# Cross-attention stack on one core: two moves at the kernel's start and one at its end

### What is the reference?

```python
def _L0_xattn_ref(hidden_states, encoder_hidden_states, mask_A, mask_B, Wq, Wk, Wv, Wo, bo, token_indices_A, token_indices_B):
    residual = hidden_states
    q = hidden_states @ Wq
    k = encoder_hidden_states @ Wk
    v = encoder_hidden_states @ Wv
    ...
    logits = jnp.einsum('bhqd,bhkd->bhqk', q, k) * scale
    suppress_A_in = 1.0 - mask_A
    suppress_B_in = 1.0 - mask_B
    col_bias = jnp.zeros((HW, T), logits.dtype)
    col_bias = col_bias.at[:, token_indices_A].set((-SUPPRESS * suppress_A_in)[:, None])
    col_bias = col_bias.at[:, token_indices_B].set((-SUPPRESS * suppress_B_in)[:, None])
    logits = logits + col_bias[None, None, :, :]
    probs = jax.nn.softmax(logits, axis=-1)
    out = jnp.einsum('bhqk,bhkd->bhqd', probs, v)
    ...
    out = out @ Wo + bo
    return out + residual
```

### What does the change do?

Three edits. The read-back `cross` of units 123 and 124 moves one slot earlier in the queue of SyncE, in front of the following `write`; that of unit 125 keeps its place behind the last `write`, with unit 124's now out of its way. The scratch `mask`, `iota_f` and a new `ours` move from the buffer of v to the PSUM bank `ps_o`, and the small step on `tok_f` moves from `make_rows` to `start_rows`. The bias product, which stood behind all pieces of slot 0 in PE's list, now stands in front of the first of them, the piece v(0, 0).

```diff
         rows_sb = v_sb[0:ROWS, 0, 0, 0:T + 4]
-        iota_f = v_sb[0:ROWS, 0, 1, 0:T]
         own, of_b = v_sb[0:ROWS, 0, 2, 0:T], v_sb[0:ROWS, 0, 3, 0:T]
...
+        mask, iota_f, ours = (ps_o[0][0:ROWS, i * T:(i + 1) * T] for i in range(3))
...
                     write(n - TLAG - 1)
-                if (n - TLAG - 1) % 2 == 1 and 2 < n - TLAG - 1 <= NS - ENDING + 1:
-                    cross((n - TLAG - 1) // 2 - 1)
+
+                m = n - TLAG - 1
+                if m % 2 == 1 and 2 < m < NS - ENDING - 4:
+                    cross(m // 2 - 1)
+                elif m % 2 == 0 and NS - ENDING - 4 <= m <= NS - ENDING:
+                    cross(m // 2 - 1)
...
+            def bias_product():
+                pe.wait_ge(ident_ready, 3)
+                pe.wait_ge(rows_ready, WIDE)
+                pe.matmul(ps_y[:, 0:WIDE * T], alpha[:, :], sel[:, :, :].rearrange("p l t -> p (l t)"), start=True,
+                          stop=True).then_inc(bias_made, 1)
...
                 for piece in PIECES.get(n, ()):
                     what, of = piece[0], piece[1:]
+                    if piece == ("v", 0, 0):
+                        bias_product()
...
-                if n == 0:
-                    pe.wait_ge(ident_ready, 3)
-                    pe.wait_ge(rows_ready, WIDE)
-                    pe.matmul(ps_y[:, 0:WIDE * T], alpha[:, :], sel[:, :, :].rearrange("p l t -> p (l t)"), start=True,
-                              stop=True).then_inc(bias_made, 1)
...
-            mask, marks = rows_sb[:, 0:T], rows_sb[:, T:T + 4]
+            marks = rows_sb[:, T:T + 4]
...
-                row_step(dve.tensor_scalar(mask, mask, -SUPPRESS, SUPPRESS, ALU.mult, ALU.add))
+                row_step(dve.tensor_scalar(mask, rows_sb[:, 0:T], -SUPPRESS, SUPPRESS, ALU.mult, ALU.add))
...
                 row_step(dve.tensor_copy(alpha[:, :], mask))
-
-            def make_rows():
                 row_after(5)
                 row_step(dve.tensor_tensor(tok_f[:, :, 0:2], tok_f[:, :, 0:2], tok_f[:, :, 2:4], ALU.add))
+
+            def make_rows():
                 row_after(6)
...
-                row_step(dve.scalar_tensor_tensor(out=of_b, in0=of_b, scalar=marks[:, 0:1], in1=own, op0=ALU.mult,
+                row_step(dve.scalar_tensor_tensor(out=ours, in0=of_b, scalar=marks[:, 0:1], in1=own, op0=ALU.mult,
                                                   op1=ALU.mult))
...
-                    dve.tensor_tensor(sel[of, layer, :], own[of], of_b[of], ALU.subtract).then_inc(rows_ready, 1)
+                    dve.tensor_tensor(sel[of, layer, :], own[of], ours[of], ALU.subtract).then_inc(rows_ready, 1)
```

### What did one profiled run look like?

One profiled execution on the slowest core, in us unless ns is written; L12 is line 12 of the kernel. 1 busy time (PEld: TensorE's weight loads), 2 busy tenths in 40 slices (PEclk: granted clock), 3 DMA queues, 4 the chain that ended last, 5 costly groups with the idle time before them and its releaser, 6 DMA issues.

```text
span 725.5 us, 22183 instructions
## 1 busy us (share of the span) xinstructions
PE 699.9 (96%) x7269; PEld 549.5 (76%) x7269; DVE 544.1 (75%) x2539; ACT 611.1 (84%) x2547; POOL 372.1 (51%) x443
## 2 busy tenths in 40 slices
PE   7889999999999999999999999999999999999995
PEld 6667777777777777887778787778787877777774
DVE  6566676676766766677898888899988998767673
ACT  4997887877988877787899999999999999777782
POOL 4663543433655423355566878866666654433331
PEclk9999999999999999999999999999999999999999
DMA  6395665655667555545777898877777787655543
GB/s 227 117 278 170 188 182 173 190 171 168 210 220 227 178 180 164 165 152 166 224 235 242 244 279 255 263 225 246 235 233 247 234 250 237 200 161 182 167 149 114
DMA packets 182785, 147.79 MB, mean 204 GB/s; under 512 B 13616, under 2 KB 145808, under 8 KB 182672
## 3 DMA queue, kind: packets, MB, share of 16 engines
q1 hardware_dynamic: 182016, 146.33, 65.4%
q10 hardware_dynamic: 656, 0.06, 0.1%
HBM read 79.22 MB, written 67.11 MB: 202 GB/s over the span
## 4 chain that ended last, share of the span: by engine, by line
PE 65%; DVE 14%; ACT 9%; issue 7%; DMA 2%; POOL 1%; SPq 1%; ACTq 0%
PE ps_p L555 12%; PE ps_p L556 11%; PE ps_p L557 11%; PE ps_o L714 10%; PE ps_s L664 9%; ACT probs L894 6%; PE ps_y L555 4%; DVE probs L1066 3%; DVE ps_s L1049 3%; PE ps_y L557 2%; PE ps_y L556 2%; DVE o_hl L1076 2%; DVE nmax L1049 1%; DMA probsT<-blocks 1%; PE ps_s L685 1%
## 5 line engine op out<-in xcount | busy, mean ns | idle before, releaser
L894 ACT ACTIVATE probs<-ps_s,nmax 128x128 f32<-128x128 f32 x1024 | 367.7, 394 | 92.7 <-DVE nmax L1049 86.0
L489 POOL TENSOR_TENSOR probs<-probs,rden 128x512 f32<-128x512 f32 x252 | 262.3, 1041 | 319.3 <-DVE rden L1060 317.9
L1049 DVE CUSTOM_DVE_ANT_0 ps_s<-ps_s,bias 128x128 f32<-128x128 f32 x768 | 199.6, 322 | 115.0 <-issue 114.4
L894 ACT ACTIVATION_READ_ACCUMULATOR probs<-ps_s,nmax 128x1 f32 x1024 | 237.7, 233 | 0.0
L1066 DVE STREAM_TRANSPOSE probs<-probs 128x512 f32<-128x512 f32 x252 | 173.9, 690 | 0.5 <-POOL probs L489 0.2
L664 PEld LDWEIGHTS ps_s<-k_sb,q_sb 64*64 64x64 f32 x3072 | 82.8, 132 | 34.8 <-ACT probs L894 22.9
L714 PE MATMUL ps_o<-probsT,v_sb 128*64 128x128 f32 x1504 | 102.8, 279 | 6.4 <-DMA probsT<-blocks 5.5
L1049 DVE DVE_READ_ACCUMULATOR2_ANT nmax<- 128x1 f32 x768 | 108.2, 141 | 0.0
L664 PE MATMUL ps_s<-k_sb,q_sb 64*64 64x128 f32 x3072 | 106.0, 275 | 2.1 <-ACT q_sb L830 1.0
L714 PEld LDWEIGHTS ps_o<-probsT,v_sb 128*64 128x64 f32 x1504 | 80.2, 136 | 23.2 <-issue 16.3
L1076 DVE TENSOR_TENSOR o_hl<-ps_o,o_hl 128x512 fp32r<-128x512 f32 x94 | 64.8, 690 | 21.6 <-ACT o_hl L868 21.5
(11 more groups left out here) (126 smaller groups left out, 1105.6 us busy)
## 6 DMA issues: line engine op xcount, KB each, us to landing
blocks<-probs SPq DMA_DIRECT2D x252, 256.0 KB, 2.7
probsT<-blocks SPq DMA_DIRECT2D x504, 128.0 KB, 2.9
raw<-in_raws SPq DMA_DIRECT2D x28, 256.0 KB, 3.9
raw<-in_raws SPq DMA_DIRECT2D x24, 192.0 KB, 3.5
xT<-in_x SPq DMA_DIRECT2D x4, 256.0 KB, 4.7
out_x<-xT SPq DMA_DIRECT2D x4, 256.0 KB, 3.7
v_sb<-in_rows ACTq DMA_DIRECT2D x1, 49.5 KB, 3.0
tok_i<-in_tokens ACTq DMA_DIRECT2D x1, 1.5 KB, 2.6
```

Of the source, the lines that this page charges most:

```text
L489: pool.tensor_tensor(p, p, rden[:, n % 4, :].unsqueeze(1).unsqueeze(3).to_broadcast([P, NB32, 4, BL]), ALU.mult).then_inc(norm_done, 1)
L894: last = act.activation(dst, src, ACT.Exp, scale=scale, bias=nmax[:, n % 4, j:j + 1], accum_out=den[:, n % 4, j:j + 1])
L1049: last = dve.tensor_tensor_reduce(sc, sc, bias[:, layer, :], 1.0, FAR, ALU.add, ALU.min, nmax[:, n % 4, j:j + 1])
```

### How long did it take before?

| what | value |
|---|---|
| median of three runs | 729.39 us |
| the profiled execution's own time | 727.32 us |
| its span in the trace | 725.5 us |
| PE busy | 699.9 us (96% of the span) |
| ACT, DVE, POOL busy | 611.1, 544.1, 372.1 us |
| PE busy, 10 to 20 us | 6.10 of 10 us |
| PE busy, 20 to 30 us | 10.00 of 10 us |
| PE busy, 30 to 40 and 40 to 50 us | 8.35 and 9.28 of 10 us |
| PE busy, 680 to 700 us | 20.00 of 20 us |
| PE busy, 705 to 710 us | 2.15 of 5 us |
| granted clock of PE, 710 to 715 us | 0.67 |

### Did it help?

The kernel now needs 0.8% less time.

| | before | after |
|---|---|---|
| median (runs) | 729.12 us (4) | 723.04 us (4) |
| lowest to highest | 727.25 to 729.45 us | 722.77 to 723.54 us |
| profiled execution, its span | 727.32, 725.5 us | 723.54, 721.7 us |

The ratio is 0.992, with a 95% interval of 0.9897 to 0.9942: 6.1 us are gained by the medians, 4.2 to 7.5 us by the interval. The two profiled executions are only 3.8 us apart; that difference of 2.3 us is one of the things to explain.

The account below looks back on a forecast made before the run. PE is full in the middle, so time changes only at the two ends, where PE stands idle. Start 2.3 us plus end 2.2 us make 4.5 us: 729.4 - 4.5 = 724.9 us, range 722.2 to 727.4 us.

Parts of the forecast that it names:

- VectorE's steps wait for GpSimd, and reading PSUM frees them: Bias rows at the start: steps slowed beside GpSimd (comparison 1.30 us, three subtractions 2.32 us) run faster with scratch in PSUM.
- 4.3 us off the chain of the rows, so that they are ready near 11.2 us: VectorE's bias rows at the start: moved scratch and early tok_f step save about 4.3 us, ready near 11.2, not 15.5 us.
- The next piece behind the idle stretch starts 2.7 us sooner: PE's list at the start: the piece at 19.98 us, after 2.53 us of idleness, starts 2.7 us sooner.
- The waits for DMA take back 0.4 us of that: Waits for DMA and GpSimd at 30 to 46 us take back some of the start's 2.7 us, leaving 2.3 us.
- 2.3 us for the start in all: Start of the kernel: the gain counted after the waits at 30 to 46 us take some back, 2.3 us.
- 2.2 us for the end: End of the kernel: unit 125's reads land near 712.0 us, against its product now at 714.24 us, gaining 2.2 us.
- The other steps: End: unit 124's reads land before PE is free at 707.3 us; unit 125's follow the last write's landing, near 707.2 us.
- The sum: Whole kernel: start and end together gain 4.5 us, 729.4 - 4.5 = 724.9 us.
- The route to the other side: Start: GpSimd still delays the rows, next piece about 0.9 us later; the end gains nothing; 730.3 us.

### Why the time fell, and where the prediction was right and wrong

The main cause is the start: with its edits alone (scratch of the bias rows in PSUM, the small step on `tok_f` earlier, and the bias product ahead of the first v piece) the kernel took 724.49 us against 728.85 us, 3.8 us less by the ratio (2.0 to 5.6 us). Neither half does it by itself: with the scratch and the `tok_f` step moved and the product in its old place the ratio was 1.0 (728.77 us), with only the product moved 1.002 (730.88 us). PE takes its list in order, so early rows are worth nothing while v(0, 0) and k(0, 1) stand in front of the product, and an early place is worth nothing, and costs 4.08 us of idleness, while the rows are late. What the start's edits take away is an idle stretch of PE of 2.5 us, and with it the fall of PE's clock that came behind it in two of the three traces that have the stretch and nothing in it.

*VectorE's steps wait for GpSimd, and reading PSUM frees them.* Right. The comparison went from 1.30 to 0.33 us beside the same work of GpSimd, and when only its one tensor operand was put back into SBUF the two comparisons took 0.83 and 1.32 us again. The Trainium skill has the rule, on the page "SBUF — State Buffer", section "Who interferes with whom": VectorE and GpSimd share a pair of SBUF ports, which one instruction holds until its end; VectorE needs it in a 2-port mode or with two SBUF inputs. The traces agree, down to the one step of the new chain that still has two SBUF inputs: it writes `ours` to PSUM and took 0.61 us, and 1.00 us with the counting row in SBUF.

*4.3 us off the chain of the rows, so that they are ready near 11.2 us.* Too much: 3.0 us, 12.5 us. The load of x was used 0.7 us later in the profiled execution (7.53 against 6.84 us) and the subtraction behind it took 1.06 us beside GpSimd, so that the chain went on at 9.17 us in both executions and the moved `tok_f` step gained nothing; the step on `ours` took 0.61 instead of 0.34 us. It cost little, 0.31 us of waiting, since PE was busy with the scores until 12.3 us.

*The next piece behind the idle stretch starts 2.7 us sooner.* Right: 17.05 instead of 19.98 us, 2.9 us.

*The waits for DMA take back 0.4 us of that.* Mis-sized: 1.0 us at the waits of PE for the first two units' blocks, where the transfers did not move by as much as the work. Between 60 and 320 us the lead over the kernel before, 2.0 us, does not change by more than 0.01 us; at the last slot it is 1.7 us.

*2.3 us for the start in all.* Mis-sized, on the low side, and this is the term that failed: the sum took the profiled execution of before for the kernel, and that one lacked a cost. In it PE's granted clock stayed at 1.00 behind the idle stretch of 2.53 us. In two other kernels with the same stretch (the kernel before with only the read-backs moved, and the one with the product in its old place), the clock fell to 0.50 for some 3 us in the trace, and from slot 0 to slot 2 (a slot is four score blocks, two slots make a unit) VectorE needed 8.01 and 8.24 us instead of 6.71 us: 1.3 and 1.5 us lost. With the stretch filled by useless products, and nothing else changed, the kernel took 727.57 against 728.72 us, 1.7 us less by the ratio (0.3 to 3.1 us), though its next piece started 0.7 us later. On the page "TensorE: Matmul & The Clock Gate" (Part 1) the Trainium skill describes a clock gate with two levels, 2.4 and 1.2 GHz; these traces agree, with 1.00 and 0.50.

How common a fall is can be estimated from the mean granted clock of every execution over its whole span (a fall behind PE's last product counts in it too, and costs nothing). Of the 53 executions of the kernel before that ran beside the experiments, 46 show 0.997 or less; the profiled one shows 0.998, better than these 46. The time follows the clock: the four executions at 0.999 have a median of 726.3 us, the 15 at 0.995 one of 729.4 us. All four of the kernel after show 0.998 to 1.000. Three of these, at 0.999 or more, took 722.8 to 723.2 us, so at like clock the two kernels are about 3.4 us apart; the rest of the 6.1 us is, by this estimate from few executions, the clock.

*2.2 us for the end.* In the two profiled executions it came out at 2.1 us: from VectorE's memset for the last slot to the end of the span there were 20.1 us before and 18.0 us after. That agreement is luck. The prediction set unit 125's product, when its reads would land, against its place before, 714.24 us; but before, PE itself held that product up, working at half clock behind its wait of 2.96 us. From unit 124's product to unit 125's it needed 3.97 us, against 2.79 us with the same order of reads and the clock at 1.00, in the kernel with the stretch filled. So 1.2 us there, and 0.4 us behind unit 125's product, are the clock's; the order of the reads is worth about 0.5 us in these traces, an estimate from the same rows. The other steps: unit 124's reads did not land before PE was free, 0.93 us of waiting was left; unit 125's reads did decide, but the last write landed 4.19 us after its issue, where about 2.8 us had been counted (704.4 to 707.2 us). Why is open: an earlier write of that trace, also right behind four reads, landed in 2.9 us. By itself the end's edit took 727.81 us, 0.7 us less by the ratio (2.0 us faster to 0.7 us slower). One execution of each kernel shows what divides the ends (late is the order of the reads before, early that of the change):

| kernel | reads of the end | last slot to end | clock there |
|---|---|---|---|
| before | late | 20.1 us | falls to 0.50 |
| the start's edits, without the end's | late | 20.2 us | falls to 0.50 |
| the scratch and `tok_f` step moved, nothing else | late | 20.4 us | falls to 0.50 |
| the product moved, nothing else | late | 20.2 us | falls to 0.50 |
| idle stretch at the start filled | late | 17.3 us | 1.00 |
| after | early | 18.0 us | 1.00 |
| the reads moved, nothing else | early | 18.3 us | 1.00 |
| after, but the counting row in SBUF | early | 20.2 us | falls to 0.50 |

The clock divides these ends more than the order of the reads does. The early reads may make a fall rarer: with the start's edits alone seven of nine executions show a mean clock of 0.997 or less, with the end's edit added none of four. These ran at different times, and no run was made to test it. At 0.999 or more the two take the same time, 722.6 and 723.1 us against 722.8 to 723.2 us.

*The sum.* 724.9 us was forecast, 723.04 us measured, inside 722.2 to 727.4 us. The two parts measured alone, 3.8 and 0.7 us, add up to 4.5 us, inside the interval of 4.2 to 7.5 us for the whole. The clock appears in no term of the forecast, although it is a large part of the gain; measured apart, the start gained 1.5 us more than its term and the end 1.5 us less, so the errors of the two cancelled. The route to the other side, in which GpSimd still holds up the rows, did not happen; with the product moved and the rows left late the kernel was indeed slower by 1.5 us, where 0.9 us had been counted.

### What carries over to other kernels?

Two edits on one chain can be worth nothing apart and everything together, so ask of each what would then end last. One profiled execution shows one course of the clock: look at the mean granted clock of the other executions before taking it for the kernel, and price an idle stretch of TensorE with and without the fall behind it. Small VectorE steps that sit beside GpSimd's work could here be freed by reading a tensor operand from a PSUM bank that was not yet in use; writing the result there did not free the step that still read two operands from SBUF.

### What did the runs show of the hardware that was not expected?

The granted clock fell to 0.50 behind idle stretches of 2.56, 2.55, 4.08 and 2.43 us at the start (in this order: only the read-backs moved; only the scratch and the `tok_f` step; only the bias product; the kernel after with its counting row in SBUF), but not behind 2.53 us in the kernel before. At the end it fell behind 2.02 us in one kernel and not behind 1.79 us in another:

```profile
717.00:719.00 2.00, 2.00 (x20) 1.71 (x17) 0.69 (x1) 0.60 (x1) 0.00 (x0) 0.50 0.01 2
```

(the kernel after with its counting row in SBUF), against

```profile
717.00:719.00 2.00, 2.00 (x23) 1.34 (x19) 0.88 (x2) 0.60 (x1) 0.00 (x0) 1.00 0.00 0
```

(only the read-backs moved). And the issue of a read-back in SyncE's queue is not of one price: the eight at the end took 5.11 us before and 3.87 us in the kernel with the stretch filled, from the same list of work. What held them up was not found.
